# Writing out the rounds of a threshold search and turning its candidate axis, in a cross-attention and mixture-of-experts kernel

## The chip, the cores and the metric

The kernel runs on one core of one Trainium2 chip. The metric is the device time of one execution in microseconds. The kernel before took 512.71, 515.72 and 515.76 us in three runs, a median of 515.72 us.

## The reference

The input x holds 4 batches of 1024 tokens with 256 values. Cross attention to 64 context rows is added to it; then 8 experts each choose, in every batch, the 256 tokens with the largest gate probability, and add what a two-layer network makes of them:

```python
x = x + attention(layernorm(x), ctx)
s = layernorm(x)
probs = softmax(s @ gate_w)                    # (4, 1024, 8)
top_p, top_idx = top_k(probs.transpose(0, 2, 1), 256)   # per batch and expert
xin = s[b, top_idx]
y = gelu(xin @ w1[e]) @ w2[e] * top_p
x = x + zeros.at[b, top_idx].add(y)
```

## The kernel before

The first stage (to 66 us of the trace) works through the 32 rows of 128 tokens in groups of four: scores, softmax, attention, the gate's logits. The last stage (from about 119 us) loops over the experts: gather of the chosen rows, two layers of matmuls with each float32 operand split into a high and a low part, and a scattered add into the output. Between the two lies the choice of tokens, and the change is in its first part alone.

The choice is a search for the 256th largest probability of each of the 32 pairs of a batch and an expert. A probability's 30 bits are looked for in two searches of 15 bits. A search has five rounds of three bits. In a round each pair has a floor (the bits found so far) and eight candidates above it, k = 0 to 7; the largest candidate that at least 256 tokens reach becomes the next floor. The four batches are worked in two halves (h = 0 and 1, two batches each) that alternate. For one half, a round is:

- try_bits (L917, VectorE): `cand` = floor or step bits, 128 values in a partition.
- compare (L922, VectorE), once for each of the half's two batches: `over` says, for each of 8 token rows, 7 candidates and 8 experts, whether a key reaches the candidate. Candidate 0 is always reached, so it isn't compared.
- TensorE (L715 to L721, a loop on its own queue): for each batch 8 matmuls of `onesb` (all ones, 128x128) with `over`, 56 columns each, add the counts up in a PSUM bank, which `counts` names. Candidate 0's count was set to 1024 by a memset before the rounds.
- keep_reached (L929, VectorE): `reached` = candidate where the count is at least 256, else 0.
- raise_floor (L935, VectorE): `floor` = the maximum of `reached` over the eight candidates.

half_round strings these together: it keeps and raises one half and, in between, compares the other half's second batch, so that TensorE counts one half while VectorE works on the other. VectorE's instructions run in the order in which they are written. bisect is a whole search: the first candidates and compares, then a loop on VectorE's queue of two passes with two rounds (four half rounds) each, then the last round's ends. The round number in this loop is a register, and `step_bits` is read at an address that comes from it.

In PSUM and in `reached`, a batch's 64 values lie candidate by candidate with the eight experts next to each other; `over` and `cand` too.

After the second search the chosen tokens get their places (L1012 to L1043), the first expert's list is made (L736, L1066), its rows are gathered, and the expert loop begins.

Of the kernel before, what the change touches and what calls it, by code (L numbers as in the profile page):

```python
# [29 lines left out]
I16 = mybir.dt.int16  # L30
ALU = mybir.AluOpType
ACT = mybir.ActivationFunctionType
AX = mybir.AxisListType

P = 128
# [10 lines left out]
def build(nc, x, xT, ctxT_in, Wq, WkT, Wv, WvT, bv, small, w1, w2, out):  # L46
    B, T, C = x.shape
    S = ctxT_in.shape[1] // B
    E, _, H = w1.shape
    CAP = 2 * T // E  # L50
    TC = T // P
# [18 lines left out]
    KT = 2 ** RB - 1  # L70
    ROUNDS = BITS // RB
    HB = B // 2
# [15 lines left out]
    with ExitStack() as stack:  # L88
        def sb(name, shape, dt):
            return stack.enter_context(nc.sbuf_tensor(name, shape, dt))  # L90

        def sem(name):
            return stack.enter_context(nc.semaphore(name))

        bank = [stack.enter_context(nc.psum_tensor(f"bank{i}", [P, 512], F32)) for i in range(4)]
# [5 lines left out]
        onesb = sb("onesb", [P, P], F16)  # L101
# [10 lines left out]
        step_bits = sb("step_bits", [P, ROUNDS, KT + 1, E], I16)  # L112
# [47 lines left out]
        floor_ = sb("floor", [P, B, E], I16)  # L160
        found = sb("found", [P, B, E], I32)
        last_bits = sb("last_bits", [P, B, E], I32)
        cand = sb("cand", [P, B, KT + 1, E], I16)
        over = sb("over", [P, B, TC, KT * E], F16)
        reached = sb("reached", [P, B, KT + 1, E], I16)
        mask = sb("mask", [P, E, 2, B, TC], F16)
        upto = sb("upto", [P, E, 2, B, TC], F16)
        place = sb("place", [P, E, 2, B, TC], F16)
# [69 lines left out]
        cand_ready = [sem(f"cand_ready{h}") for h in range(2)]  # L238
        over_ready = [[sem(f"over_ready{h}_{b}") for b in range(HB)] for h in range(2)]
# [60 lines left out]

        def counts(h):

            return bank[h][:, 0:HB * (KT + 1) * E].rearrange("p (b n) -> p b n", b=HB)

        def bases(i, n):

# [2 lines left out]
        def half(ap, h):  # L309
            return ap[:, h * HB:(h + 1) * HB]  # L310
# [303 lines left out]
        def _(pe):  # L614
# [5 lines left out]
            for m in range(KC):  # L620
                for k in range(KC):
                    t = pe.matmul((bank[3][:, 0:256], wide[:, 3, 0:256])[m], wkT[:, k, m * P:(m + 1) * P], ctxT[:, k, :],
                                  start=(k == 0), stop=(k == KC - 1))
# [3 lines left out]
            for k in range(KC):  # L627
                t = pe.matmul(wide[:, 2, 0:E], inv_c[:], gate_sb[:, k, :], start=(k == 0), stop=(k == KC - 1))
# [86 lines left out]
            with pe.Fori(0, 2 * ROUNDS) as r:  # L715
                for h in range(2):
                    for b in range(HB):
                        pe.wait_ge(over_ready[h][b], r + 1)
                        for c in range(TC):
                            t = pe.matmul(counts(h)[:, b, E:], onesb[:], over[:, h * HB + b, c, :],  # L720
                                          start=(c == 0), stop=(c == TC - 1))  # L721
                    t.then_inc(counted[h], 1)

# [92 lines left out]
        def _(dve):  # L816
# [66 lines left out]
            def variances(lo, hi):  # L883
# [17 lines left out]
                                     scalar=-1.0, in1=rs2[:].unsqueeze(2), op0=ALU.mult, op1=ALU.mult).then_inc(nb2_ready, 1)  # L901
# [9 lines left out]
            def flat(ap):  # L911
                return ap.rearrange("p b c e -> p (b c e)")


            def try_bits(h, r, n):
                full = [P, HB, KT + 1, E]
                dve.tensor_tensor(half(cand, h), half(floor_, h).unsqueeze(2).to_broadcast(full),  # L917
                                  step_bits[:, bass.ds(r, 1)].to_broadcast(full), ALU.bitwise_or).then_inc(cand_ready[h], 1)

            def compare(h, b, n):  # L920
                dve.wait_ge(cand_ready[h], n + 1)
                dve.tensor_tensor(  # L922
                    half(over, h)[:, b].rearrange("p c (k e) -> p c k e", k=KT),
                    half(key, h)[:, b].unsqueeze(2).to_broadcast([P, TC, KT, E]),
                    half(cand, h)[:, b, 1:].unsqueeze(1).to_broadcast([P, TC, KT, E]), ALU.is_ge).then_inc(over_ready[h][b], 1)

            def keep_reached(h, n):
                dve.wait_ge(counted[h], n + 1)
                dve.scalar_tensor_tensor(out=half(reached, h).rearrange("p b k e -> p b (k e)"), in0=counts(h),  # L929
                                         scalar=float(CAP), in1=half(cand, h).rearrange("p b k e -> p b (k e)"),  # L930
                                         op0=ALU.is_ge, op1=ALU.mult).then_inc(reached_ready[h], 1)

            def raise_floor(h, n):
                dve.wait_ge(reached_ready[h], n + 1)
                dve.tensor_reduce(half(floor_, h), half(reached, h).rearrange("p b k e -> p b e k"), AX.X,  # L935
                                  ALU.max).then_inc(floor_ready[h], 1)

            def half_round(h, r, n, n_other):
                keep_reached(h, n)
                compare(1 - h, HB - 1, n_other)  # L940
                raise_floor(h, n)
                dve.wait_ge(floor_ready[h], n + 1)
                try_bits(h, r + 1, n + 1)
                for b in range(HB - 1):
                    compare(h, b, n + 1)
# [3 lines left out]
            def bisect(n0):  # L949
                try_bits(0, 0, n0)  # L950
                try_bits(1, 0, n0)
                for b in range(HB):
                    compare(0, b, n0)
                for b in range(HB - 1):
                    compare(1, b, n0)
                UR = 2
                assert (ROUNDS - 1) % UR == 0
                with dve.Fori(0, (ROUNDS - 1) // UR) as q:
                    for i in range(UR):
                        r = q * UR + i  # L960
                        half_round(0, r, n0 + r, n0 + r)
                        half_round(1, r, n0 + r, n0 + r + 1)
                last = n0 + ROUNDS - 1
                keep_reached(0, last)
                compare(1, HB - 1, last)
                raise_floor(0, last)
                dve.wait_ge(floor_ready[0], last + 1)

            def end_half_1(last):
                keep_reached(1, last)  # L970
                raise_floor(1, last)
                dve.wait_ge(floor_ready[1], last + 1)
# [4 lines left out]
            dve.tensor_scalar(flat(lower[:]), flat(prob[:].bitcast(I32)), 2 ** BITS - 1, None,  # L977
                              ALU.bitwise_and).then_inc(key_parts, 1)
            for h in range(2):
                dve.memset(counts(h)[:, :, 0:E], float(T))  # L980
            dve.wait_ge(bits_ready, ROUNDS + 1)
            dve.wait_ge(key_parts, 1)
            dve.tensor_copy(flat(key[:]), flat(upper[:])).then_inc(key_ready, 1)
            dve.wait_ge(key_ready, 1)
            bisect(0)
            end_half_1(ROUNDS - 1)

# [3 lines left out]
            for b in range(B):  # L991
                t = dve.tensor_tensor(above_found[:, b], upper[:, b], floor_[:, b].unsqueeze(1).to_broadcast([P, TC, E]),
                                      ALU.subtract)
            t.then_inc(key_parts, 1)
            for h in range(2):
# [5 lines left out]
                                     in1=flat(lower[:]), op0=ALU.mult, op1=ALU.add).then_inc(key_parts, 1)  # L1001
# [3 lines left out]
                              ALU.max).then_inc(key_ready, 1)  # L1005
            dve.wait_ge(key_ready, 2)
            bisect(ROUNDS)

            def place_chosen(i, lo, hi):
# [196 lines left out]
```

## Time and profile before

| | |
|---|---|
| median of three runs | 515.72 us |
| the profiled execution's own time | 514.52 us |
| its span, first to last instruction | 512.8 us |
| TensorE busy | 461.0 us (90%) |
| VectorE busy | 303.6 us (59%) |
| ScalarE busy | 212.0 us (41%) |
| GpSimd busy | 188.3 us (37%) |
| the two searches | 71 to 105 us |

PE is TensorE's matmuls, PEld its weight loads, DVE is VectorE, ACT ScalarE, POOL GpSimd, SP SyncE; a q behind the name marks what the engine's sequencer handles itself. Matmuls are pipelined, and their ends are modelled in the trace, so that the durations of neighbours overlap. VectorE's instructions overlap a little as well: the next one's start stands before the end of the one ahead where no wait lies between. A start-to-start distance is therefore the price of an instruction in a row of them.

### The profile page before, as it was taken

The page shows a single profiled execution, that of the slowest core. Times are in us where ns is not written, and L with a number is a line of the kernel's source. Part 1 is how long each engine was busy: PE and PEld are TensorE (multiplying, and loading weights), DVE is VectorE, ACT ScalarE, POOL GpSimd, SP SyncE. Part 2 cuts the span into 40 slices and gives each one's busy share as a digit, 9 for nine tenths or more (in the row PEclk, how much of TensorE's full clock was granted, in tenths as well). Part 3 has the DMA queues.
Part 4 walks back from the last instruction along what each step waited for, and adds up shares of the span by engine and source line. Part 5 has one row for each costly group of instructions (what it writes and reads, how often), then busy time and mean ns, then how long its engine had stood idle before and what let it go on. Part 6 is the DMA issues. An engine that isn't in the chain of part 4 may idle for free.

```text
span 512.8 us, 9352 instructions
## 1 busy us (share of the span) xinstructions
PE 461.0 (90%) x3168; PEld 409.6 (80%) x3168; DVE 303.6 (59%) x805; ACT 212.0 (41%) x508; POOL 188.3 (37%) x161
## 2 busy tenths in 40 slices
PE   6999725719999999999999999999999999999990
PEld 5887523518999999989998999899899989999980
DVE  3688479887557555664665565547545655655330
ACT  2367579102245424543452454245425524442320
POOL 3211310023064508352823564073518244731404
PEclk9999765558999999999999999999999999999996
DMA  8963736002423434271417243432615171512203
GB/s 294 359 200 115 253 129 254 0 20 66 165 57 72 120 85 73 53 201 28 81 26 200 49 77 84 121 66 60 169 46 83 32 205 42 83 16 27 31 12 41
DMA packets 35651, 52.44 MB, mean 102 GB/s; under 512 B 2994, under 2 KB 28979, under 8 KB 35123
## 3 DMA queue, kind: packets, MB, share of 16 engines
q1 hardware_dynamic: 22384, 34.37, 20.2%
q0 software_dynamic: 12288, 17.08, 19.0%
q10 hardware_dynamic: 962, 0.80, 0.5%
q8 instruction: 8, 0.13, 0.1%
q14 instruction: 9, 0.07, 0.0%
HBM read 35.17 MB, written 16.92 MB: 102 GB/s over the span
## 4 chain that ended last, share of the span: by engine, by line
PE 85%; DVE 9%; issue 2%; ACT 1%; POOL 1%; DMA 1%; DVEq 0%; ACTq 0%; POOLq 0%
PE wide L775 36%; PE bank L761 35%; PE bank L616 4%; PE wide L708 3%; PE bank L696 2%; DVE over L922 2%; DVE floor L935 1%; POOL out_dram L440 1%; PE bank L736 1%; DVE cand L917 1%; DVE reached L929 1%; ACT ysb L509 1%; PE bank L720 1%; DMA wkT<-in_Wk_turned_dram 1%; PE wide L616 1%
## 5 line engine op out<-in xcount | busy, mean ns | idle before, releaser
L775 PE MATMUL wide<-w2hi,hhi 128*128 128x256 f32 x512 | 147.7, 288 | 0.0
L440 POOL DMA_INDIRECT out_dram<-ysb,sidx x64 | 105.1, 1643 | 112.2 <-ACT ysb L577 95.4
L775 PE MATMUL wide<-w2hi,hlo 128*128 128x256 f32 x512 | 144.8, 283 | 0.0
L775 PE MATMUL wide<-w2lo,hhi 128*128 128x256 f32 x512 | 144.4, 282 | 0.0
L567 ACT ACTIVATE hraw<-bank 128x512 f32<-128x512 f32 x128 | 76.5, 598 | 136.0 <-PE bank L761 136.0
L432 POOL DMA_INDIRECT xg<-xn_rows,gidx x64 | 65.2, 1019 | 157.4 <-issue 89.3
L1078 DVE CAST hhi<-hraw 128x512 fp32r<-128x512 f32 x128 | 54.9, 429 | 95.9 <-ACT hraw L567 95.9
L775 PEld LDWEIGHTS wide<-w2hi,hhi 128*128 128x128 f32 x512 | 96.8, 189 | 4.0
L775 PEld LDWEIGHTS wide<-w2lo,hhi 128*128 128x128 f32 x512 | 96.6, 189 | 3.7
L775 PEld LDWEIGHTS wide<-w2hi,hlo 128*128 128x128 f32 x512 | 96.5, 188 | 0.0
L1080 DVE TENSOR_TENSOR hlo<-hraw,hhi 128x512 fp32r<-128x512 f32 x128 | 88.8, 694 | 4.4
L761 PE MATMUL bank<-xhi,w1hi 128*128 128x512 f32 x256 | 80.1, 394 | 0.1
L761 PE MATMUL bank<-xhi,w1lo 128*128 128x512 f32 x256 | 80.0, 393 | 0.0
L761 PE MATMUL bank<-xlo,w1hi 128*128 128x512 f32 x256 | 79.7, 392 | 0.0
L561 ACT ACTIVATE xhi<-bank 128x512 fp32r<-128x512 f32 x32 | 19.1, 600 | 95.7 <-PE bank L616 95.7
L761 PEld LDWEIGHTS bank<-xhi,w1lo 128*128 128x128 f32 x256 | 48.1, 188 | 11.2
L761 PEld LDWEIGHTS bank<-xlo,w1hi 128*128 128x128 f32 x256 | 48.0, 188 | 11.3 <-DVE xlo L1071 0.2
L1071 DVE TENSOR_TENSOR xlo<-bank,xhi 128x512 fp32r<-128x512 f32 x32 | 22.0, 691 | 44.9 <-ACT xhi L561 44.9
L761 PEld LDWEIGHTS bank<-xhi,w1hi 128*128 128x128 f32 x256 | 39.8, 188 | 0.5 <-ACT xhi L561 0.3
L720 PE MATMUL bank<-over,onesb 128*128 128x56 f16 x320 | 20.7, 228 | 20.5 <-DVE over L922 20.4
L720 PEld LDWEIGHTS bank<-over,onesb 128*128 128x128 f16 x320 | 16.3, 121 | 25.2 <-DVE over L922 24.0
L551 ACT ACTIVATE w2hi<-raw 128x256 fp32r<-128x256 f32 x64 | 26.0, 415 | 17.0 <-PE wide L775 17.0
(138 smaller groups left out, 450.5 us busy)
## 6 DMA issues: line engine op xcount, KB each, us to landing
raw<-in_w_dram SPq DMA_DIRECT2D x16, 1024.0 KB, 7.8
xn_rows<-x_all SPq DMA_DIRECT2D x4, 1060.0 KB, 4.0
raw<-in_x_turned_dram SPq DMA_DIRECT2D x8, 512.0 KB, 8.7
x_all<-in_x_dram SPq DMA_DIRECT2D x8, 512.0 KB, 9.7
out_dram<-x_all SPq DMA_DIRECT2D x8, 512.0 KB, 3.2
xg<-xn_rows,gidx POOLq DMA_INDIRECT x64, 2.8
out_dram<-ysb,sidx POOLq DMA_INDIRECT x64, 4.0
ctxT<-in_ctx_turned_dram ACTq DMA_DIRECT2D x1, 256.0 KB, 3.4
```

Of the source, the lines that this page charges most:

```text
L432: pool.indirect_dma_start(out=xg[g][:, i, :], out_offset=None, in_=xn_dram, in_offset=at).then_inc(gathered[g], 16)
L440: pool.indirect_dma_start(out=out_rows, out_offset=at, in_=ysb[g][:, i, :], in_offset=None, compute_op=ALU.add).then_inc(rows_added, 16)
L551: act.activation(w2hi[:, j], w2raw[:, j], ACT.Copy).then_inc(w2_hi, 1)
L561: act.activation(xhi[g][:, k], bank[src][:], ACT.Copy).then_inc(x_hi, 1)
L567: act.activation(hraw[s % 2][:], bank[s % 2][:], ACT.Gelu).then_inc(gelu_done, 1)
L616: return pe.transpose(dst, src, ident[:])
L720: t = pe.matmul(counts(h)[:, b, E:], onesb[:], over[:, h * HB + b, c, :], start=(c == 0), stop=(c == TC - 1))
L761: t = pe.matmul(bank[s % 2][:], w[:, j, k, :], xx[g][:, k, :], start=(m == 0), stop=(m == 5))
L775: t = pe.matmul(o, hh[s % 4][:, i * P:(i + 1) * P], w[:, j, :], start=(j == 0 and m == 0 and i % 2 == 0), stop=(j == HC - 1 and m == 2), s ...
L1071: dve.tensor_tensor(xlo[g][:, k], bank[src][:], xhi[g][:, k].bitcast(F32), ALU.subtract).then_inc(x_split, 1)
L1078: dve.tensor_copy(hhi[s % 4][:], hraw[s % 2][:]).then_inc(h_hi, 1)
L1080: dve.tensor_tensor(hlo[s % 4][:], hraw[s % 2][:], hhi[s % 4][:].bitcast(F32), ALU.subtract).then_inc(h_split, 1)
```

## The change

Three things change, all in the search. The loop over rounds on VectorE's queue is written out: the round's number becomes a constant, and so does the address in `step_bits`. The loop on TensorE's queue stays. `counts` and `reached` are turned, so that the eight candidates of a batch and expert lie next to each other: raise_floor reads its eight values side by side, and the matmuls read `over` with a step of 8 values (16 bytes) and write eight runs of seven counts, with a gap of one (candidate 0) between them. `cand` is kept candidate by candidate, now with both batches of a half inside a candidate: compare reads it as before in runs of eight experts, and keep_reached reads it with a step of 16 values (32 bytes).

```diff
-        cand = sb("cand", [P, B, KT + 1, E], I16)
+        cand = sb("cand", [P, 2, KT + 1, HB, E], I16)
-        reached = sb("reached", [P, B, KT + 1, E], I16)
+        reached = sb("reached", [P, B, E, KT + 1], I16)
...
-            return bank[h][:, 0:HB * (KT + 1) * E].rearrange("p (b n) -> p b n", b=HB)
+            return bank[h][:, 0:HB * (KT + 1) * E].rearrange("p (b e k) -> p b e k", b=HB, e=E)
...
-                            t = pe.matmul(counts(h)[:, b, E:], onesb[:], over[:, h * HB + b, c, :],
+                            t = pe.matmul(counts(h)[:, b, :, 1:], onesb[:], over[:, h * HB + b, c, :].rearrange("p (k e) -> p e k", e=E),
                                           start=(c == 0), stop=(c == TC - 1))
...
-                full = [P, HB, KT + 1, E]
-                dve.tensor_tensor(half(cand, h), half(floor_, h).unsqueeze(2).to_broadcast(full),
-                                  step_bits[:, bass.ds(r, 1)].to_broadcast(full), ALU.bitwise_or).then_inc(cand_ready[h], 1)
+                full = [P, KT + 1, HB, E]
+                dve.tensor_tensor(cand[:, h], half(floor_, h).unsqueeze(1).to_broadcast(full),
+                                  step_bits[:, r].unsqueeze(2).to_broadcast(full), ALU.bitwise_or).then_inc(cand_ready[h], 1)
...
-                dve.scalar_tensor_tensor(out=half(reached, h).rearrange("p b k e -> p b (k e)"), in0=counts(h),
-                                         scalar=float(CAP), in1=half(cand, h).rearrange("p b k e -> p b (k e)"),
+                dve.scalar_tensor_tensor(out=half(reached, h).rearrange("p b e k -> p (b e) k"),
+                                         in0=counts(h).rearrange("p b e k -> p (b e) k"), scalar=float(CAP),
+                                         in1=cand[:, h].rearrange("p k b e -> p (b e) k"),
...
-                dve.tensor_reduce(half(floor_, h), half(reached, h).rearrange("p b k e -> p b e k"), AX.X,
+                dve.tensor_reduce(half(floor_, h), half(reached, h), AX.X,
...
-                UR = 2
-                assert (ROUNDS - 1) % UR == 0
-                with dve.Fori(0, (ROUNDS - 1) // UR) as q:
-                    for i in range(UR):
-                        r = q * UR + i
-                        half_round(0, r, n0 + r, n0 + r)
-                        half_round(1, r, n0 + r, n0 + r + 1)
+                for r in range(ROUNDS - 1):
+                    half_round(0, r, n0 + r, n0 + r)
+                    half_round(1, r, n0 + r, n0 + r + 1)
```

On VectorE, a half round of the half h = 0 inside the loop read before (`floor_ready0`, `counted0` and the like are the semaphores that the instructions wait for; ISA and REGISTER_ALU are register instructions):

```order
L929 SCALAR_TENSOR_TENSOR reached<-bank0,cand 128x128 [waits counted0]
L922 TENSOR_TENSOR over<-key,cand 128x448 [waits cand_ready1]
L935 TENSOR_REDUCE floor<-reached 128x16 [waits reached_ready0]
L917 ISA [waits floor_ready0]
L917 TENSOR_TENSOR cand<-floor,step_bits 128x128
L921 REGISTER_ALU
L922 TENSOR_TENSOR over<-key,cand 128x448 [waits cand_ready0]
```

The same half round on VectorE now (raise_floor's line has become L936):

```order
L929 SCALAR_TENSOR_TENSOR reached<-bank0,cand 128x128 [waits counted0]
L922 TENSOR_TENSOR over<-key,cand 128x448 [waits cand_ready1]
L936 TENSOR_REDUCE floor<-reached 128x16 [waits reached_ready0]
L917 TENSOR_TENSOR cand<-floor,step_bits 128x128 [waits floor_ready0]
L922 TENSOR_TENSOR over<-key,cand 128x448 [waits cand_ready0]
```

The order of the work is the same; the two register instructions are gone, and the wait for the floor has moved from the register instruction to try_bits itself.

On TensorE's queue, the counting of one half began before with (the first batch's eight matmuls, then the second's):

```order
L715 ISA
L720 MATMUL bank<-over,onesb 128x56 [waits over_ready0_0]
L720 MATMUL bank<-over,onesb 128x56 x7
L720 MATMUL bank<-over,onesb 128x56 [waits over_ready0_1]
L720 MATMUL bank<-over,onesb 128x56 x7
```

and begins now with:

```order
L715 ISA
L720 MATMUL bank<-over,onesb 128x8x7 [waits over_ready0_0]
L720 MATMUL bank<-over,onesb 128x8x7 x7
L720 MATMUL bank<-over,onesb 128x8x7 [waits over_ready0_1]
L720 MATMUL bank<-over,onesb 128x8x7 x7
```

Nothing moved there; each matmul keeps its 56 columns and writes them as eight runs of seven.

## Rows read from the trace of the kernel before

**Rows 1.** The page: its span, and the chain that ended last by engine.

```profile
span 512.8 us, 9352 instructions
...
PE 85%; DVE 9%; issue 2%; ACT 1%; POOL 1%; DMA 1%; DVEq 0%; ACTq 0%; POOLq 0%
```

**Rows 2.** The chain in order of time, about the searches' end: start, us, what.

```profile
113.87 1.10 DVE upto L1023
...
118.96 0.55 PE bank L616 x4
```

**Rows 3.** Groups of the searches: line, engine, operation, shapes, count | busy, mean ns | idle before.

```profile
L720 PE MATMUL bank<-over,onesb 128*128 128x56 f16 x320 | 20.7, 228 | 20.5 <-DVE over L922 20.4
...
L935 DVE TENSOR_REDUCE floor<-reached 128x16 int16<-128x128 int16 x20 | 7.4, 369 | 0.1
L929 DVE SCALAR_TENSOR_TENSOR reached<-bank,cand 128x128 int16<-128x128 f32 x20 | 5.7, 286 | 1.7 <-PE bank L720 1.7
```

**Rows 4.** Timeline of a search's start, two half rounds, and its end: start, us, what.

```profile
71.95 1.30 PE L720 MATMUL bank<-over,onesb 128*128 128x56 f16 x24 [8.98 <-DVE over L922]
72.92 0.29 DVE L929 SCALAR_TENSOR_TENSOR reached<-bank,cand 128x128 int16<-128x128 f32 x1 [0.42 <-PE bank L720]
...
74.21 0.39 DVE L922 TENSOR_TENSOR over<-key,cand 128x448 f16<-128x448 int16 x1
74.52 0.28 DVE L929 SCALAR_TENSOR_TENSOR reached<-bank,cand 128x128 int16<-128x128 f32 x1
...
74.66 1.05 PE L720 MATMUL bank<-over,onesb 128*128 128x56 f16 x16 [0.54 <-DVE over L922]
74.72 0.38 DVE L922 TENSOR_TENSOR over<-key,cand 128x448 f16<-128x448 int16 x1
75.02 0.37 DVE L935 TENSOR_REDUCE floor<-reached 128x16 int16<-128x128 int16 x1
...
75.99 0.28 DVE L929 SCALAR_TENSOR_TENSOR reached<-bank,cand 128x128 int16<-128x128 f32 x1
...
77.58 0.28 DVE L929 SCALAR_TENSOR_TENSOR reached<-bank,cand 128x128 int16<-128x128 f32 x1
...
85.27 0.28 DVE L929 SCALAR_TENSOR_TENSOR reached<-bank,cand 128x128 int16<-128x128 f32 x1
...
86.57 0.29 DVE L929 SCALAR_TENSOR_TENSOR reached<-bank,cand 128x128 int16<-128x128 f32 x1 [0.43 <-PE bank L720]
```

**Rows 5.** One line's instructions: the register work of try_bits (ns min/median/max).

```profile
L917 DVEq FUSED_REGOPS  x8: 57/69/75, 73.8 to 100.8; - x8
```

**Rows 6.** Groups on DVE elsewhere, contiguous and strided (columns as in Rows 3).

```profile
L1080 DVE TENSOR_TENSOR hlo<-hraw,hhi 128x512 fp32r<-128x512 f32 x128 | 88.8, 694 | 4.4
...
L1091 DVE TENSOR_TENSOR w2lo<-raw,w2hi 128x256 fp32r<-128x256 f32 x64 | 26.8, 425 | 6.5 <-ACT w2hi L551 5.9
...
L1012 DVE TENSOR_TENSOR mask<-prob,found 128x224 f16<-128x224 f32 x2 | 1.0, 549 | 0.0
L818 DVE TENSOR_REDUCE wq_mean<-wq_sb 128x2 f32<-128x512 f32 x1 | 0.7, 687 | 5.7 <-DMA wq_sb<-in_Wq_dram 5.7
...
L897 DVE TENSOR_REDUCE gmax<-logits 128x32 f32<-128x256 f32 x1 | 0.4, 421 | 0.0
```

**Rows 7.** Timeline: strided matmuls behind the searches and in the expert loop.

```profile
108.63 0.70 PE L736 MATMUL bank<-tok_val,onehot 128*128 128x32 f16 x8 [2.25 <-DVE tok_val L1053]
...
115.02 0.26 PE L728 MATMUL wide<-upto,before 128*128 128x56 f16 x1 [5.69 <-DVE upto L1023]
...
115.10 0.23 PE L729 MATMUL wide<-upto,onesb 128*128 128x28 f16 x1
...
134.29 0.71 PE L736 MATMUL bank<-tok_val,onehot 128*128 128x32 f16 x8
```

**Rows 8.** Stretches: length, PE busy (count), granted clock, DMA share, GB/s.

```profile
72.00:106.00 34.00, 20.63 (x320) 0.50 0.31 128
...
134.00:135.00 1.00, 1.00 (x11) 1.00 0.45 137
```

More of the change, by code:

```diff
@@ L924, in compare @@
                     half(key, h)[:, b].unsqueeze(2).to_broadcast([P, TC, KT, E]),
-                    half(cand, h)[:, b, 1:].unsqueeze(1).to_broadcast([P, TC, KT, E]), ALU.is_ge).then_inc(over_ready[h][b], 1)
+                    cand[:, h, 1:, b].unsqueeze(1).to_broadcast([P, TC, KT, E]), ALU.is_ge).then_inc(over_ready[h][b], 1)
             def keep_reached(h, n):
                 dve.wait_ge(counted[h], n + 1)
-                dve.scalar_tensor_tensor(out=half(reached, h).rearrange("p b k e -> p b (k e)"), in0=counts(h),
-                                         scalar=float(CAP), in1=half(cand, h).rearrange("p b k e -> p b (k e)"),
+                dve.scalar_tensor_tensor(out=half(reached, h).rearrange("p b e k -> p (b e) k"),
+                                         in0=counts(h).rearrange("p b e k -> p (b e) k"), scalar=float(CAP),
+                                         in1=cand[:, h].rearrange("p k b e -> p (b e) k"),
                                          op0=ALU.is_ge, op1=ALU.mult).then_inc(reached_ready[h], 1)
@@ L979, in _ @@
             for h in range(2):
-                dve.memset(counts(h)[:, :, 0:E], float(T))
+                dve.memset(counts(h)[:, :, :, 0:1], float(T))
             dve.wait_ge(bits_ready, ROUNDS + 1)
```

## Prediction

> **What bounds the kernel now.** I begin with the chain that ended last [rows 1]: 85% of it is TensorE, nearly all of it in the expert loop, which the change doesn't touch; VectorE has 9%. The change lies in the two searches, from 71 to 105 us, and there VectorE carries the chain. In time order [rows 2] the chain goes on from the searches through VectorE's scan (113.87 us) to the first expert's rows on TensorE (118.96 us) without a stretch that something else covers. So what the searches gain or lose goes one for one into the time, and nothing else changes.
>
> Inside a search the timeline [rows 4] shows VectorE starting the next instruction as soon as it can. A half round without register work takes 75.99 - 74.52 = 1.47 us; the one after it, with register work, 77.58 - 75.99 = 1.59. From the first keep_reached to the ninth, eight half rounds later, it is 85.27 - 72.92 = 12.35 us, 1.54 each.
>
> TensorE runs beside it, and how far it is behind the limit decides this case. Its way through a half round, from one keep_reached to the other half's, is: 0.20 to the start of the compare between them (74.52 to 74.72), 0.38 for that compare, 0.06 to the first matmul (a compare from 74.21 ends at 74.60, matmuls start at 74.66), seven steps to the eighth matmul, its duration, and about 0.03 to keep_reached. A step is 47 ns: 24 matmuls in 1.30 us with 0.228 for the last [rows 3, 4]. That makes 0.20 + 0.38 + 0.06 + 0.33 + 0.23 + 0.03 = 1.23 us. VectorE's own pace is 1.47, so TensorE has 0.24 us to spare, or 30 ns for each of the eight matmuls. Only at a search's start and end is it waited for, 0.42 and 0.43 us in the rows.
>
> **The change, part by part.**
>
> *Rounds written out.* The register instruction ahead of try_bits stands there 8 times, 69 ns each [rows 5], and with its handing over makes the 1.59 out of 1.47. It goes in every second half round, and so does one jump back per search. If VectorE stays the bound, 8 half rounds at 1.47 take 11.76 us in place of 12.35: 0.59 less per search. That is the most this part can give. Straight code in place of the loop adds 24 instructions to the program; I price them at nothing, since neither the stretch ahead of the searches nor that behind them shows VectorE waiting for code.
>
> *raise_floor.* It reads with a step of 16 bytes now and takes 369 ns for 128 values [rows 3]. Reductions of contiguous values took 687 ns for 512 and 421 for 256 [rows 6]: 1.04 ns a value, so 421 - 133 = 288 ns for 128. I take 288, 81 less. Bounds: 369 and 288; no row shows a reduction that is quicker for a value.
>
> *keep_reached.* The stepped reading hasn't gone, it has moved: `cand` is read here with a step of 32 bytes, and 286 ns [rows 3] were for contiguous values. raise_floor's step costs those 81 ns. The mask instruction reads the probabilities with a step of 32 bytes and takes 549 ns for 224 values; contiguous ones would be 425 - 32 x 1.05 = 391, from 694 for 512 and 425 for 256 [rows 6], so its step costs 0.71 ns a value, 90 for 128. Bounds 0 (the other operand comes from PSUM and might hide it) and 90; I take 85, since both rows with a step pay. VectorE's own pace then stays about 1.47: 85 more, 81 less.
>
> *The counting matmuls.* `over` is read with a step of 16 bytes. The nearest row is the rank matmul, with the same 56 columns, the same step, the same type and a plain weight load behind it: it starts at 115.02, the next at 115.10 [rows 7], 80 ns in place of 47, and its duration is 0.26 in place of 0.23. Bounds: 47, if the step is free, and 115, from the list's matmuls, which read 32 columns with that step in (0.70 - 0.24) / 7 = 66 ns, 2.05 ns a column; their weights are read with a step too, so that this is an upper end. I take 80. TensorE's clock isn't what sets it: the granted clock is 0.50 in the searches and 1.00 at 134 us (the levels of 1.2 and 2.4 GHz) [rows 8], and the list's matmuls go at the same pace at both, 0.70 and 0.71 for eight [rows 7]. So a denser TensorE that is granted more wouldn't be quicker here.
>
> The Trainium skill ("SBUF — State Buffer", the section on the DMA port swizzle, its note on cachelines) says that one can stride for free over 8 values of two bytes. By it the matmuls would stay at 47 ns, and the result would be the second rival's. raise_floor's row, with just that step, speaks against it: 369 ns against 288.
>
> *Small things.* try_bits and compare still read and write runs of eight or more; both memsets stay small and lie ahead of a wait. Nothing.
>
> **The sum.** TensorE's way becomes 0.285 + 0.38 + 0.06 + 7 x 0.080 + 0.26 + 0.03 = 1.58 us, above VectorE's 1.47: the bound changes hands, and the gain of the written-out loop is gone. Per search:
>
> - Start: 16 matmuls ahead of the first keep_reached, 33 ns more each: +0.53.
> - Eight half rounds: 8 x 1.58 - 12.35 = +0.29.
> - The last half (85.27 to 86.57, where TensorE is waited for already): 8 x 0.033 + 0.085 = +0.35.
> - The last keep_reached and raise_floor: +0.085 - 0.081 = 0.
>
> That is 1.17 us, for two searches 2.3. The profiled execution took 514.52 us; 516.8 is the forecast. The median of the runs stands 1.2 above that execution, and the three runs spread over 3 us, so 1% (5.2 us) is about the least that a measurement can tell from no change.
>
> **Rivals.**
>
> 1. *keep_reached's step is hidden by its PSUM operand.* It stays at 286 ns. VectorE's pace is then 1.39 and TensorE's way 1.50, with some 0.02 more because the two batches' matmuls touch. Start +0.53, half rounds 8 x 1.52 - 12.35 = -0.19, last half +0.26, last raise_floor -0.08: +0.5 per search, 515.6. For it: PSUM's operand is slow anyway. Against: both stepped rows pay.
> 2. *The matmuls read the step for free.* TensorE keeps its room. With keep_reached at 371 ns, VectorE's 1.47 rules: -0.59 per search, 513.3. With keep_reached at 286 as well, 1.39: 8 x 1.39 - 12.35 = -1.23, with the last raise_floor -1.31 per search, 511.9. Against it stands the rank matmul's row, which is a single one.
> 3. *Slower by over 1%: TensorE itself becomes the bound.* At the list's 2.05 ns a column, a matmul takes 115 ns, the 16 of a half round 1.84 us, more than either way. Start 16 x 0.068 = +1.09, half rounds 8 x 1.84 - 12.35 = +2.37, last half 8 x 0.068 + 0.085 = +0.63: 4.1 per search, 522.7. It passes 1% from about 97 ns a matmul (1.38 + 0.80 + 0.49 = 2.7 per search). For it: the matmuls also write PSUM in runs of seven with gaps, which no row here shows for such runs. The Trainium skill ("Advanced Engine Details and Errata", PSUM Cachelines) says that any access in PSUM that isn't contiguous slows matmuls significantly; it names no factor, and by it this rival would be the likelier. Against: the list's matmuls pay for their weights as well.
>
> That the change doesn't do what it says can be left out, as the order shows both the loop gone and the runs of seven.
>
> **Chances.** Forecast 0.55, rival 1 0.15, rival 2 0.17, rival 3 0.10, something outside the searches 0.03. The range: 512.0 takes in most of rival 2, 520.5 the forecast with a matmul of 90 ns or the runs' spread of 1.5 us above it; left out are rival 3 and the edges, less than 2 in 10. Faster by over 1%: 0.02, as even the best case, 511.9, is a gain of 0.5%. Slower by over 1%: 0.10, rival 3. Within 1%: 0.88.
>
> **What would show it.** In the changed kernel's timeline the 16 matmuls at a search's start take about 1.46 us from first start to last end, not 0.94; keep_reached takes about 370 ns and raise_floor 288; half rounds are evenly 1.58 us; and VectorE's waits list keep_reached behind TensorE some 20 times, not 4 times. Steps of 47 ns mean rival 2, of 97 ns and more rival 3, a keep_reached of 286 ns rival 1. I am wrong as a whole if the searches' length stays the same and the time moves.

## The result: slower by 1.4%, and all of it in the searches

The changed kernel takes 521.88 us (median of 4 runs, 520.21 to 522.41) against 514.44 us before (median of 4, the three above and one of 513.16): a ratio of 1.0141, interval 1.0095 to 1.0187. The forecast was 516.8 with a range up to 520.5; it is outside.

The profiled executions differ by 521.58 - 514.52 = 7.06 us. The page of the changed kernel, its span and the chain by engine and by line:

```profile
span 519.9 us, 9322 instructions
...
PE 90%; DVE 4%; ACT 2%; issue 1%; POOL 1%; DMA 1%; ACTq 0%; DVEq 0%; POOLq 0%
PE wide L775 35%; PE bank L761 34%; PE bank L720 7%; PE bank L616 4%; PE wide L708 3%; PE bank L696 2%; POOL out_dram L440 1%; PE bank L736 1%; ACT ysb L509 1%; DMA wkT<-in_Wk_turned_dram 1%; PE wide L616 1%; DVE x_all L848 1%; DVE w1lo L1083 1%; PE bank L622 0%; PE wide L661 0%
```

VectorE's share of the chain has fallen from 9% [rows 1] to 4%, and the counting matmuls (L720) have come in with 7%, from 1%: by this chain the searches are TensorE's now. The groups of the searches, and VectorE's waits (who waited for whom: us, times, longest):

```profile
L720 PE MATMUL bank<-over,onesb 128*128 128x56 f16 x320 | 36.1, 286 | 12.2 <-DVE over L922 12.2
...
L929 DVE SCALAR_TENSOR_TENSOR reached<-bank,cand 128x128 int16<-128x128 f32 x20 | 7.7, 384 | 8.3 <-PE bank L720 8.3
L936 DVE TENSOR_REDUCE floor<-reached 128x16 int16<-128x128 int16 x20 | 5.6, 280 | 0.1
```

```profile
DVE reached L929 <- PE bank L720: 8.3, 20, 1.4
```

Against [rows 3]: raise_floor 369 to 280 ns, keep_reached 286 to 384, nearly the same time moved from one to the other, and TensorE's 320 matmuls are busy for 36.1 us instead of 20.7. All twenty keep_reached wait for TensorE.

A search's start and two half rounds in the timeline of the changed kernel (PEld is the load of a matmul's weights):

```profile
71.70 2.46 PEld L720 LDWEIGHTS bank<-over,onesb 128*128 128x128 f16 x24 [9.38 <-DVE over L922]
...
73.61 0.39 DVE L929 SCALAR_TENSOR_TENSOR reached<-bank,cand 128x128 int16<-128x128 f32 x1 [1.36 <-PE bank L720]
...
74.35 1.62 PEld L720 LDWEIGHTS bank<-over,onesb 128*128 128x128 f16 x16 [0.20 <-DVE over L922]
...
75.41 0.39 DVE L929 SCALAR_TENSOR_TENSOR reached<-bank,cand 128x128 int16<-128x128 f32 x1 [0.23 <-PE bank L720]
75.71 0.38 DVE L922 TENSOR_TENSOR over<-key,cand 128x448 f16<-128x448 int16 x1
76.02 0.28 DVE L936 TENSOR_REDUCE floor<-reached 128x16 int16<-128x128 int16 x1
76.15 1.63 PEld L720 LDWEIGHTS bank<-over,onesb 128*128 128x128 f16 x16 [0.17 <-DVE over L922]
...
77.20 0.39 DVE L929 SCALAR_TENSOR_TENSOR reached<-bank,cand 128x128 int16<-128x128 f32 x1 [0.23 <-PE bank L720]
```

From the first matmul, which starts with the first load at 71.70, to the first keep_reached there are 15 steps, the last matmul's own 0.29 us and 0.03 us to keep_reached: (73.61 - 71.70 - 0.32) / 15 = 106 ns a step, where [rows 4] give (72.92 - 71.95 - 0.26) / 15 = 47. A half round is 75.41 to 77.20, 1.79 us. And TensorE has to wait in it: its loads stand still for 0.17 to 0.20 us until the half's second compare ends. Sixteen steps in a row would be 16 x 0.106 = 1.70 us, so the half round's length is the way around keep_reached, compare and matmuls, and not TensorE's work alone.

The search's end, in the same columns:

```profile
87.98 0.39 DVE L929 SCALAR_TENSOR_TENSOR reached<-bank,cand 128x128 int16<-128x128 f32 x1 [0.23 <-PE bank L720]
...
89.85 0.38 DVE L929 SCALAR_TENSOR_TENSOR reached<-bank,cand 128x128 int16<-128x128 f32 x1 [0.98 <-PE bank L720]
```

So a search is longer by: its start (73.61 - 71.70) - (72.92 - 71.95) = 0.94; eight half rounds (87.98 - 73.61) - 12.35 = 2.02; its last half (89.85 - 87.98) - 1.30 = 0.57. That is 3.5 us, for two searches 7.1, the whole difference of the profiled executions.

### The profile page after: what moved, and what is told of

It is laid out like the page before. It is cut to its first block, busy times and chain, and to the rows that moved or that the text cites. A ratio compares the mean times of both kernels' runs of the same rounds, so it can differ in the third digit from the quotient of the medians.

```text
span 519.9 us, 9322 instructions
## 1 busy us (share of the span) xinstructions
PE 476.5 (92%) x3168; PEld 423.5 (81%) x3168; DVE 306.6 (59%) x805; ACT 210.8 (41%) x508; POOL 186.5 (36%) x161
## 4 chain that ended last, share of the span: by engine, by line
PE 90%; DVE 4%; ACT 2%; issue 1%; POOL 1%; DMA 1%; ACTq 0%; DVEq 0%; POOLq 0%
PE wide L775 35%; PE bank L761 34%; PE bank L720 7%; PE bank L616 4%; PE wide L708 3%; PE bank L696 2%; POOL out_dram L440 1%; PE bank L736 1%; ACT ysb L509 1%; DMA wkT<-in_Wk_turned_dram 1%; PE wide L616 1%; DVE x_all L848 1%; DVE w1lo L1083 1%; PE bank L622 0%; PE wide L661 0%
## 5 line engine op out<-in xcount | busy, mean ns | idle before, releaser
L440 POOL DMA_INDIRECT out_dram<-ysb,sidx x64 | 103.0, 1610 | 113.9 <-ACT ysb L577 97.1
L720 PE MATMUL bank<-over,onesb 128*128 128x56 f16 x320 | 36.1, 286 | 12.2 <-DVE over L922 12.2
L720 PEld LDWEIGHTS bank<-over,onesb 128*128 128x128 f16 x320 | 30.4, 125 | 17.9 <-DVE over L922 15.9
```

Of the source, the lines that this page charges most:

```text
L440: pool.indirect_dma_start(out=out_rows, out_offset=at, in_=ysb[g][:, i, :], in_offset=None, compute_op=ALU.add).then_inc(rows_added, 16)
L720: t = pe.matmul(counts(h)[:, b, :, 1:], onesb[:], over[:, h * HB + b, c, :].rearrange("p (k e) -> p e k", e=E), start=(c == 0), stop=(c == ...
```

## Experiments

The theory after the result: TensorE's stepped reading of `over` costs 106 ns a matmul and has made TensorE the bound; the rest of the change is worth the 1.2 us of the written-out loop. Its rival: the gaps that the matmuls write into PSUM cost the part above 80 ns, or more.

**The rounds alone** (`e1_loop`; the layouts of before):

```diff
-                with dve.Fori(0, (ROUNDS - 1) // UR) as q:
...
+                for r in range(ROUNDS - 1):
...
-                                  step_bits[:, bass.ds(r, 1)].to_broadcast(full), ALU.bitwise_or)
+                                  step_bits[:, r].unsqueeze(1).to_broadcast(full), ALU.bitwise_or)
```

> Only the rounds are written out; counts, reached and cand stay candidate by candidate as before. The counting matmuls keep 47 ns a step, VectorE stays the bound, and every half round takes 1.47 us in place of 1.47 and 1.59 by turns: 0.59 us less per search, 1.2 in all, a ratio of 0.998. If straight code on VectorE has a price of its own (waiting for code), the half rounds stay at 1.54 on the mean and the ratio is 1.000 or more.

Measured: 0.9978 (0.9956 to 1.0000), medians 514.46 and 515.12 us. Two half rounds of its timeline:

```profile
74.89 0.28 DVE L929 SCALAR_TENSOR_TENSOR reached<-bank,cand 128x128 int16<-128x128 f32 x1
...
76.37 0.28 DVE L929 SCALAR_TENSOR_TENSOR reached<-bank,cand 128x128 int16<-128x128 f32 x1
...
77.84 0.28 DVE L929 SCALAR_TENSOR_TENSOR reached<-bank,cand 128x128 int16<-128x128 f32 x1
```

1.48 and 1.47 us, with no 1.59 between them. From its first matmul to its last keep_reached a search takes 14.09 and 14.03 us, where it took 14.62 and 14.61 before: 1.1 us less for the two. The interval of the times reaches 1.0000, so it is the trace that shows the gain. The written-out loop gives what it was priced at, and straight code costs nothing visible.

**The layouts alone** (`e2_turned`; the changed kernel with the loop put back):

```diff
-                for r in range(ROUNDS - 1):
+                with dve.Fori(0, (ROUNDS - 1) // UR) as q:
```

> Only the layouts are turned; the loop over rounds with its registers stays. If TensorE is what bounds a half round (steps of 107 ns), the register work hides behind it: half rounds of 1.79 us as in the changed kernel, the searches 7 us longer than before. If the two parts simply add up, half rounds alternate between 1.79 and 1.91 and it is 1 us slower than the changed kernel.

Measured, one run: 520.56 us. Its half rounds:

```profile
73.89 0.39 DVE L929 SCALAR_TENSOR_TENSOR reached<-bank,cand 128x128 int16<-128x128 f32 x1
...
75.74 0.39 DVE L929 SCALAR_TENSOR_TENSOR reached<-bank,cand 128x128 int16<-128x128 f32 x1 [0.28 <-PE bank L720]
...
77.54 0.39 DVE L929 SCALAR_TENSOR_TENSOR reached<-bank,cand 128x128 int16<-128x128 f32 x1
```

1.85 and 1.80 by turns: between the two expectations, and the time isn't above the changed kernel's. Some 0.05 of the register work's 0.12 us still shows where it delays the next compare, the rest hides behind TensorE. The layouts alone cause the loss: without the written-out loop it is there as well.

**Turning in PSUM instead** (`e5_writeturned`):

```diff
-                            t = pe.matmul(counts(h)[:, b, :, 1:], onesb[:], over[:, h * HB + b, c, :].rearrange("p (k e) -> p e k", e=E),
+                            t = pe.matmul(counts(h)[:, b, :, 1:].rearrange("p e k -> p k e"), onesb[:], over[:, h * HB + b, c, :].rearrange("p (k e) -> p k e", e=E),
```

> The changed kernel, but the matmuls read over side by side and do the turning when they write PSUM (a step of 8 counts, 32 bytes, for each of the 56 columns). Theory reading: what costs is the stepped reading in SBUF, so the step falls back to 47 ns, VectorE bounds again (keep_reached 385 and raise_floor 280 ns cancel each other) and half rounds take 1.48 us: a ratio of 0.998 to before. Theory writing: what costs is PSUM written with gaps, so a step in every column makes it worse than 107 ns and the ratio 1.014 or more.

Measured: 1.0024 (1.0007 to 1.0042), medians 515.84 and 515.12 us, which neither theory had (the profiled execution, 513.55 us, is among the shortest of its 12). Two stretches of it (length, PE busy, PEld busy, granted clock, DMA share, GB/s), of the counting matmuls alone:

```profile
70.00:76.00 6.00, 5.92 (x58) 5.05 (x59) 0.50 0.45 184
77.00:86.00 9.00, 6.58 (x96) 4.68 (x92) 1.00 0.70 288
```

At the granted clock of 0.50 TensorE is busy nearly throughout, and 58 matmuls take 5.9 us; in the records one starts 93 ns after the other (median), and a half round is 1.70 us. Then, after 6 us in which it had hardly stood still, TensorE is granted 1.00 (from 1.2 to 2.4 GHz), a matmul starts 49 ns after the other, and half rounds take 1.47. So a step in what matmuls write does cost, and its price falls with the higher clock. In the changed kernel TensorE's records were as dense and the granted clock stayed at 0.50 (its two searches, in the same columns):

```profile
71.70:89.80 18.10, 18.04 (x160) 15.22 (x160) 0.50 0.58 241
92.90:110.90 18.00, 17.97 (x160) 15.22 (x160) 0.50 0.00 0
```

Why the clock rose in the one and not in the other these runs don't tell. Nor do they show whether the price of the stepped reading would fall with it, except that the list's matmuls of [rows 7] go at the same pace at both levels.

**Turning when VectorE writes** (`e6_reachturned`; rounds written out, matmuls as before):

```diff
-                dve.scalar_tensor_tensor(out=half(reached, h).rearrange("p b k e -> p b (k e)"), in0=counts(h),
-                                         scalar=float(CAP), in1=half(cand, h).rearrange("p b k e -> p b (k e)"),
+                dve.scalar_tensor_tensor(out=reached[:, h].rearrange("p e b k -> p (b k) e"),
+                                         in0=counts(h).rearrange("p b (k e) -> p (b k) e", e=E),
+                                         scalar=float(CAP), in1=half(cand, h).rearrange("p b k e -> p (b k) e"),
```

> Rounds written out, matmuls and counts as before, but keep_reached writes its result turned (a step of 32 bytes on the output), so that raise_floor reads side by side in 280 ns. If a step in what VectorE writes is free, keep_reached stays at 286 ns and half rounds take 1.39 us: 2.6 us less than before, a ratio of 0.995. If writing with a step costs what reading with a step does, keep_reached takes about 380 ns and the ratio is 0.998 as with the rounds alone.

Measured: 1.0060 (1.0037 to 1.0083), and both expectations miss:

```profile
L929 DVE SCALAR_TENSOR_TENSOR reached<-bank,cand 128x128 int16<-128x128 f32 x20 | 14.0, 699 | 1.9 <-PE bank L720 1.9
L936 DVE TENSOR_REDUCE floor<-reached 128x16 int16<-128x128 int16 x20 | 5.5, 275 | 0.1
```

```profile
74.95 0.69 DVE L929 SCALAR_TENSOR_TENSOR reached<-bank,cand 128x128 int16<-128x128 f32 x1
75.28 0.58 DVE L922 TENSOR_TENSOR over<-key,cand 128x448 f16<-128x448 int16 x1
75.78 0.27 DVE L936 TENSOR_REDUCE floor<-reached 128x16 int16<-128x128 int16 x1
...
76.66 0.72 DVE L929 SCALAR_TENSOR_TENSOR reached<-bank,cand 128x128 int16<-128x128 f32 x1
```

keep_reached's record is 699 ns long, but part of it overlaps the next compare, whose record has become longer too. The price is read from start to start. From keep_reached to the compare it is 0.33 us, where it was 0.20 [rows 4], and from there to raise_floor 0.50, where it was 0.30: 0.33 us more in all, and a half round takes 1.71. So two-byte values written with a step of 32 bytes cost 0.33 / 128 = 2.6 ns each, over three times what the stepped reading costs (384 - 286 = 98 ns for 128, 0.8 each).

**Stepped reading without gaps** (`e3_readstep`):

```diff
-        over = sb("over", [P, B, TC, KT * E], F16)
+        over = sb("over", [P, B, TC, (KT + 1) * E], F16)
...
-                            t = pe.matmul(counts(h)[:, b, :, 1:], onesb[:], over[:, h * HB + b, c, :].rearrange("p (k e) -> p e k", e=E),
+                            t = pe.matmul(counts(h)[:, b], onesb[:], over[:, h * HB + b, c, :].rearrange("p (k e) -> p e k", e=E),
```

> The changed kernel with candidate 0 compared and counted as well: matmuls of 64 columns that read over with the step of 16 bytes and write PSUM without a gap. Theory reading: the step is 64/56 of 107 ns or a little less, 117 to 122 ns. Theory writing (the gaps cost 24 ns of the 107, the reading 83): 64/56 of 83, about 95 ns.

Measured, one run: 525.08 us; the median distance from one counting matmul's start to the next is 110 ns. That lies between the two expectations, 15 from the rival's and 7 from the theory's, and didn't decide by itself. A column costs 1.7 ns here, less than in the kinds of 56 columns below (1.8 to 1.9); these runs don't tell why.

**Gaps without stepped reading** (`e4_writegaps`):

```diff
-                    half(over, h)[:, b].rearrange("p c (k e) -> p c k e", k=KT),
+                    half(over, h)[:, b].rearrange("p c (e k) -> p c k e", k=KT),
...
-                            t = pe.matmul(counts(h)[:, b, :, 1:], onesb[:], over[:, h * HB + b, c, :].rearrange("p (k e) -> p e k", e=E),
+                            t = pe.matmul(counts(h)[:, b, :, 1:], onesb[:], over[:, h * HB + b, c, :].rearrange("p (e k) -> p e k", e=E),
```

> The changed kernel with over stored expert by expert, so that the matmuls read 56 values side by side and write eight runs of seven with gaps, as the changed kernel does. VectorE's compares get slower by it (its inner axis is turned), so only TensorE's step counts here. Theory reading: 47 ns. Theory writing: 70 ns or more.

Measured, one run: 566.78 us, for the compares' sake. In its timeline a batch of eight:

```profile
75.58 0.61 PE L720 MATMUL bank<-over,onesb 128*128 128x56 f16 x8 [1.13 <-DVE over L922]
```

(0.61 - 0.24) / 7 = 53 ns, 0.24 being a matmul's own duration there. The gaps alone cost 6 ns, not 24: the rival falls. The compares, which now write two-byte values with a step of 14 bytes, have records of 1,898 ns instead of 386. From start to start, raise_floor follows such a compare after 1.54 us, where it was 0.30 before [rows 4]: (1.54 - 0.30) / 448 = 2.8 ns a value, a price like that of the turned writing by VectorE above.

**Half the columns** (`e7_halfcols`):

```diff
-                        for c in range(TC):
-                            t = pe.matmul(counts(h)[:, b, :, 1:], onesb[:], over[:, h * HB + b, c, :].rearrange("p (k e) -> p e k", e=E),
+                        for lo in (0, E // 2):
+                            for c in range(TC):
+                                t = pe.matmul(counts(h)[:, b, lo:lo + E // 2, 1:], onesb[:],
+                                              over[:, h * HB + b, c, :].rearrange("p (k e) -> p e k", e=E)[:, lo:lo + E // 2],
```

> The changed kernel with each counting matmul cut in two by experts: 28 columns, twice as many matmuls and weight loads. If 107 ns are 83 for 56 stepped columns and 24 that the next weight load takes beside them, a step is 41 + 24 = 65 ns, and a half round's 32 take 2.1 us. If the price goes by columns alone, a step is 54 ns and a half round stays at 1.79.

Measured, one run: 522.00 us, a median of 55 ns from start to start, half rounds of 1.81. The first of its matmuls stand in the timeline as

```profile
72.05 6.18 PE L721 MATMUL bank<-over,onesb 128*128 128x28 f16 x108 [8.97 <-DVE over L924]
```

Twice the weight loads and half the columns leave the time where it was, so the price goes by columns (1.9 to 2.0 ns each), and the fixed 24 ns for the weight load beside a stepped matmul are ruled out.

**The price by itself** (`e8_steps`): the kernel before, with seven kinds of eight matmuls in TensorE's idle time behind the list, whose results are not used:

```diff
+            for i in range(8):
+                pe.matmul(side, onesb[:], flat_over[:, 0:56], start=(i == 0), stop=(i == 7))
...
+                pe.matmul(runs, onesb[:], flat_over[:, 0:56].rearrange("p (e k) -> p e k", k=7), start=(i == 0), stop=(i == 7))
...
+                pe.matmul(side, onesb[:], flat_over[:, 0:112:2], start=(i == 0), stop=(i == 7))
...
+                pe.matmul(side, onesb[:], flat_over[:, 0:224:4], start=(i == 0), stop=(i == 7))
...
+                pe.matmul(side, onesb[:], flat_over[:, 0:448:8], start=(i == 0), stop=(i == 7))
...
+                pe.matmul(side, onesb[:], flat_over[:, 0:56].rearrange("p (k e) -> p e k", e=8), start=(i == 0), stop=(i == 7))
...
+                pe.matmul(runs, onesb[:], flat_over[:, 0:56].rearrange("p (k e) -> p e k", e=8), start=(i == 0), stop=(i == 7))
```

> The kernel before with 56 more matmuls in TensorE's idle time behind the first expert's list: seven kinds of eight in a row, 56 columns each of the last over with onesb as the weights, and results that nobody reads. A matmul's step inside a kind, by what the two runs with 64 columns and with gaps alone showed: side by side 47 ns; side by side written in runs of seven 53; a step of 16 bytes written side by side 97; turned as in the changed kernel, written side by side 97, in runs of seven 107. Steps of 4 and 8 bytes have no row: between 47 and 97. If the price of 80 that the forecast took from the rank matmul's row holds for a queue of many, the three kinds with 16 bytes take 80 to 84.

Measured, one run: 515.09 us, against a median of 514.95 before. Its timeline, the kinds in this order, and the rank matmul behind them:

```profile
109.39 0.55 PE L789 MATMUL wide<-over,onesb 128*128 128x56 f16 x8
109.77 0.61 PE L791 MATMUL wide<-over,onesb 128*128 128x56 f16 x8
110.19 0.56 PE L793 MATMUL wide<-over,onesb 128*128 128x56 f16 x8
110.57 0.58 PE L795 MATMUL wide<-over,onesb 128*128 128x56 f16 x8
110.97 1.00 PE L797 MATMUL wide<-over,onesb 128*128 128x56 f16 x8
111.79 1.03 PE L799 MATMUL wide<-over,onesb 128*128 128x56 f16 x8
112.64 1.04 PE L801 MATMUL wide<-over,onesb 128*128 128x56 f16 x8
115.27 0.26 PE L728 MATMUL wide<-upto,before 128*128 128x56 f16 x1 [1.60 <-DVE upto L1040]
115.36 0.23 PE L729 MATMUL wide<-upto,onesb 128*128 128x28 f16 x1
```

Less a matmul's own duration (0.23, 0.24 and 0.28 to 0.29) and divided by seven: side by side 46 ns, in runs of seven 53, a step of 4 bytes 47, of 8 bytes 50 (51 to 53 in the last four), of 16 bytes 103, turned and written side by side 106, turned in runs of seven 107. The two kinds of 16 bytes that are written side by side were expected at 97. So the stepped reading makes nearly the whole price, and beside it the gaps cost 1 ns. The searches were over by then and VectorE at other work (gidx and w1lo), so the price doesn't come from what VectorE does in the searches either. The same kernel's rank matmul, one alone behind idle time, is followed after 0.09 us, 83 ns in the records' full resolution, although it reads with the very step that costs 103 in a row of eight. In the changed kernel too the first matmul behind idle time is followed after 84 ns (median of 36) and the others after 105 to 112. Why the first one is quicker these runs don't tell. It isn't so in every row: among the list's eight (L736) the first is followed after 88 ns here and the others after 62 to 65.

**All turning in keep_reached** (`e9_readturned`; the changed kernel, counts candidate by candidate):

```diff
-            return bank[h][:, 0:HB * (KT + 1) * E].rearrange("p (b e k) -> p b e k", b=HB, e=E)
+            return bank[h][:, 0:HB * (KT + 1) * E].rearrange("p (k b e) -> p k b e", b=HB, e=E)
...
-                            t = pe.matmul(counts(h)[:, b, :, 1:], onesb[:], over[:, h * HB + b, c, :].rearrange("p (k e) -> p e k", e=E),
+                            t = pe.matmul(counts(h)[:, 1:, b], onesb[:], over[:, h * HB + b, c, :].rearrange("p (k e) -> p k e", e=E),
...
-                                         in0=counts(h).rearrange("p b e k -> p (b e) k"), scalar=float(CAP),
+                                         in0=counts(h).rearrange("p k b e -> p (b e) k"), scalar=float(CAP),
```

> The changed kernel with counts kept candidate by candidate in PSUM: matmuls read over side by side and write runs of eight, and all the turning is done by keep_reached, which reads counts with a step of 64 bytes in PSUM and cand with a step of 32 in SBUF, and writes side by side. TensorE's step falls to 47 to 53 ns and VectorE bounds. If the two stepped readings run beside each other, keep_reached takes 385 ns as in the changed kernel, half rounds 1.48 us, a ratio of 0.998 to before; if they add up, some 480 ns and 1.57 us, a ratio of 1.001.

Measured: 0.9969 (0.9948 to 0.9991), medians 513.57 and 514.95 us: faster than both kernels, and no different from the rounds alone within the intervals.

```profile
L720 PE MATMUL bank<-over,onesb 128*128 128x56 f16 x320 | 21.4, 228 | 18.8 <-DVE over L922 18.2
...
L929 DVE SCALAR_TENSOR_TENSOR reached<-bank,cand 128x128 int16<-128x128 f32 x20 | 7.5, 375 | 1.9 <-PE bank L720 1.9
L936 DVE TENSOR_REDUCE floor<-reached 128x16 int16<-128x128 int16 x20 | 5.6, 280 | 0.1
```

Matmuls are back at 228 ns and keep_reached waits in all for 1.9 us, not 8.3. The two stepped readings of keep_reached run beside each other, at 375 ns. With TensorE out of the way, the layouts are worth what VectorE's two terms say: nothing.

## Why the prediction was wrong

**The step that failed** is the price of the counting matmuls, "I take 80": it measured 106 on the mean of a search's start, and 107 from the second step of a row on. Everything behind it follows from the prediction's own formula. With 0.30 + 0.38 + 0.06 for keep_reached, compare and the way to TensorE, 84 + 6 x 107 = 0.73 for the seven steps, and 0.29 + 0.03, TensorE's way is 1.79 us, which is the half round of the trace. The start was forecast at +0.53 and came at +0.94, the half rounds at +0.29 and came at +2.02, the last half at +0.35 and came at +0.57.

**Why 80 was wrong.** The rank matmul of [rows 7] matched in columns, step and type, but it stood alone behind idle time, and a counting matmul stands in a row of eight. What was taken was the distance after the first one; the row had no second. The other row, eight in a row at 2.05 ns a column, was set aside as an upper end because its weights are read with a step too. It was the better one: the three kinds with this step give 103 to 107 for 56 columns, 1.8 to 1.9 ns each, and halving the columns shows no fixed price of the load. Read step by step in the records, the list's row comes nearer still: its first distance is 86 ns and the median of the six behind it 62, 1.9 ns a column, 109 for 56 columns; the 2.05 had the first one in it.

**The rivals.** The third one's outcome came about, 522.7 against 521.88 measured, past its own threshold of 97 ns. Its mechanism didn't: sixteen matmuls in a row are 1.71 us and the half round is 1.79, with the loads standing still for 0.17 to 0.20, so it is the forecast's way around compare, matmuls and keep_reached that got longer, with a price near the rival's. That its number came so near is in part luck. Gaps in PSUM, named for it, have next to no part. Its chance of 0.10 was too small for a bound that rested on a row of eight, and the range's upper end should have taken it in. The second one asked for 47 ns a step and is refuted.

**What held.** The bound changed hands from VectorE to TensorE, as forecast. keep_reached and raise_floor exchanged their times (371 and 288 forecast, 384 and 280 measured), and nothing came of it. The written-out loop is worth 1.47 in place of 1.59 in every second half round where VectorE bounds. The searches' 7.1 us are the whole difference, so outside them nothing changed on balance. That PSUM might hide keep_reached's step (rival 1) is refuted.

**The two rules of the prediction.** The note on cachelines in the Trainium skill ("SBUF — State Buffer", the section on the DMA port swizzle) lets one stride for free over 8 values of two bytes, and the same note asks for at least two accesses to a line of 16 bytes. Here a step of 2 or 4 values was free or nearly so (47 and 50 ns) and one of 8 doubled the time (103), so the measurement decides against the upper end of that figure and agrees with the two accesses. The rule of the Trainium skill ("Advanced Engine Details and Errata", PSUM Cachelines) that any access which isn't contiguous slows matmuls significantly holds for a step in each column (93 ns a matmul at the lower clock in the turned writing) and hardly for runs of seven with gaps (53 ns against 47).

## What to carry to other kernels

A layout that takes a step out of one instruction puts it into another; count the readers and writers of a tile on every engine, and put the step where an engine has room or where another slow operand covers it. A price for a row of matmuls is read from a row of matmuls, and from its later steps: the first step can be shorter than those that follow (84 ns against 107 here) or longer (86 against 62 in the list). An engine with 30 ns a matmul to spare isn't off the path, so its own way around the loop has to be added up, with the uncertain price at both ends, before a gain elsewhere is counted.

## What was not expected of the hardware

- Two-byte values that VectorE writes with a step cost some 2.6 ns (32 bytes) and 2.8 ns (14 bytes) each from start to start, over three times as much as reading with a step of 16 or 32 bytes costs (0.7 to 0.8 ns).
- On TensorE a stepped reading of two-byte values jumps in price between a step of 8 bytes (50 ns for 56 columns) and one of 16 (103).
- With matmuls that write PSUM with a step in every column, TensorE was busy for 5.9 of 6 us at 0.50, and the granted clock then rose to 1.00 in the middle of the search, where the matmuls went from 93 to 49 ns from start to start. With the stepped reading it was busy for 18.0 of a search's 18.1 us, and the granted clock stayed at 0.50.
